# Contracting attention scores and row maxima over all 128 rows of the array, the spare rows zero

### What is the reference?

```python
x = x + attn_a(layernorm(x))      # windowed attention, 16 heads of 8, and a latent path
x = x + ffn(layernorm(x))         # causal attention, 16 heads of 8, then an MLP of 512
x = x + attn_b(layernorm(x))      # attention over channels
x = x + ffn(layernorm(x))         # causal attention again

# inside each causal attention
a = jnp.einsum('bhqd,bhkd->bhqk', q, k) * hd ** (-0.5)
a = jax.nn.softmax(jnp.where(mask, -1000000000.0, a), axis=-1)
out = jnp.einsum('bhqk,bhkd->bhqd', a, v)
```

### Which lines change?

The row tiles grow from 74 to 128 partitions. The two rows of maxima and of ones move from 72 and 73 to 126 and 127. Rows 64 to 127 of both pairs of tiles are cleared at the start, one pair by VectorE and the other by GpSimd, and the transfers of the ones wait for that. The loads then write rows 0 to 71 as before. Rows 72 to 125 stay zero for the whole kernel. The maxima contract rows 0 to 125, the scores rows 0 to 127.

```diff
-ROWS = KROWS + 2
+TOP = P - 2
-        QA = [sb(f"q_rows{i}", [ROWS, CPB, G, CH], BF16) for i in range(2)]
-        KA = [sb(f"k_rows{i}", [ROWS, G, S], BF16) for i in range(2)]
+        QA = [sb(f"q_rows{i}", [P, CPB, G, CH], BF16) for i in range(2)]
+        KA = [sb(f"k_rows{i}", [P, G, S], BF16) for i in range(2)]
...
+        s_spare = [sem(f"spare_rows{i}_cleared") for i in range(2)]
...
+        def clear_spare(memset, i):
+            memset(KA[i][BD:P, :, :].rearrange("p g t -> p (g t)").bitcast(F32), 0.0).then_inc(s_spare[i], 1)
+            memset(QA[i][BD:P, :, :, :].rearrange("p c g t -> p (c g t)").bitcast(F32), 0.0).then_inc(s_spare[i], 1)
...
                     mm = nc.tensor.matmul(bank[:, at + k:at + k + w],
-                                          QA[g.par][0:KROWS, qb // HQ, j, qb % HQ * P:(qb % HQ + 1) * P],
-                                          KA[g.par][0:KROWS, j, k0 + k:k0 + k + w], start=(at + k) % 512 == 0,
+                                          QA[g.par][0:TOP, qb // HQ, j, qb % HQ * P:(qb % HQ + 1) * P],
+                                          KA[g.par][0:TOP, j, k0 + k:k0 + k + w], start=(at + k) % 512 == 0,
...
+            clear_spare(v.memset, 0)
             in_turn(D_RING, core(), side())
...
             for i in range(2):
+                sp.wait_ge(s_spare[i], 2)
+            for i in range(2):
                 for j in range(G):
                     for h in range(2):
-                        sp.dma_start(KA[i][KROWS:ROWS, j, h * CH:(h + 1) * CH], k_ones[:, :]).then_inc(s_ones, 16)
+                        sp.dma_start(KA[i][TOP:P, j, h * CH:(h + 1) * CH], k_ones[:, :]).then_inc(s_ones, 16)
...
-                sp.dma_start(QA[g.par][KROWS:ROWS, half, :, :].rearrange("r j (q t) -> r (j q) t", t=P),
+                sp.dma_start(QA[g.par][TOP:P, half, :, :].rearrange("r j (q t) -> r (j q) t", t=P),
                              nrow[half][:, :]).then_inc(s_rows[half], 16)
...
             link(g_.memset(loc_t[:, :], 0.0))
+            clear_spare(g_.memset, 1)
+            pool.wait_ge(s_spare[1], 2)
             root("a0", nscale[:, tiles_of(0)], spread[:, tiles_of(0)])
```

### What does the profiler show before the change?

How to read it: one execution, slowest core, us unless ns; L and a number is a source line. 1 busy time by engine, 2 the same in 40 slices (tenths; PEclk the granted TensorE clock), 3 DMA queues, 4 the chain that set the end, 5 groups by cost and what they waited for, 6 DMA issues and landing times.

```text
span 1076.4 us, 16936 instructions
## 1 busy us (share of the span) xinstructions
PE 939.9 (87%) x6769; PEld 469.0 (44%) x6769; DVE 677.7 (63%) x1199; ACT 506.3 (47%) x936; POOL 100.7 (9%) x114
## 2 busy tenths in 40 slices
PE   5699899898988999988898988888989898899957
PEld 2356465453424333434544334345443343443335
DVE  6485756765786776765646747756467577466333
ACT  3234254462444665535345654443357544356721
POOL 5012200030003000010010300100103001000010
PEclk9899799997979999979999989889999997899988
DMA  3514311114101031100000041101000400010000
GB/s 107 121 44 128 106 46 46 45 46 123 46 18 29 23 113 35 45 1 23 23 23 23 2 126 35 30 0 24 23 24 20 126 23 23 7 40 24 20 1 20
DMA packets 54750, 47.96 MB, mean 45 GB/s; under 512 B 7624, under 2 KB 54416, under 8 KB 54544
## 3 DMA queue, kind: packets, MB, share of 16 engines
q1 hardware_dynamic: 52816, 46.33, 15.8%
q10 hardware_dynamic: 1856, 0.55, 0.2%
HBM read 32.81 MB, written 13.63 MB: 43 GB/s over the span
## 4 chain that ended last, share of the span: by engine, by line
PE 51%; DVE 23%; issue 16%; DMA 3%; ACT 2%; SPq 2%; ACTq 1%; POOL 1%; POOLq 0%; DVEq 0%
DVE neg_max L1102 11%; PE pv_bank L498 11%; PE max_bank L447 9%; PE score_bank L474 8%; PE max_bank L454 3%; PE score_bank L479 3%; DMA k_rows<-qk_parts 2%; PE max_bank L520 2%; PE max_bank L705 2%; PE max_bank L721 2%; PE max_bank L660 2%; DVE stats L1115 1%; SPq L1456 1%; PE score_bank L510 1%; PE score_bank L528 1%
## 5 line engine op out<-in xcount | busy, mean ns | idle before, releaser
L888 ACT ACTIVATE probs<-score_bank 128x512 f32<-128x512 f32 (+1 forms) x728 | 398.9, 581 | 426.0 <-PE score_bank L479 301.3
L1102 DVE TENSOR_REDUCE neg_max<-max_bank 128x4 f32<-128x1024 f32 (+7 forms) x416 | 425.8, 1046 | 230.5 <-PE max_bank L454 229.0
L447 PE MATMUL max_bank<-k_rows,q_rows 72*128 72x256 bf16 (+3 forms) x1024 | 235.1, 329 | 69.0 <-DVE neg_max L1102 43.8
L474 PE MATMUL score_bank<-q_rows,k_rows 74*128 74x512 bf16 (+3 forms) x1056 | 269.8, 322 | 2.0 <-ACT probs L888 0.7
L498 PE MATMUL pv_bank<-probs,v_all 128*9 128x512 f32 (+3 forms) x2112 | 220.0, 491 | 0.8 <-ACT probs L888 0.5
L474 PEld LDWEIGHTS score_bank<-q_rows,k_rows 74*128 74x128 bf16 x1056 | 92.2, 101 | 176.5 <-issue 78.5
L447 PEld LDWEIGHTS max_bank<-k_rows,q_rows 72*128 72x128 bf16 x1024 | 86.0, 102 | 166.8 <-DVE neg_max L1102 73.4
L1518 POOL TENSOR_TENSOR nscale<-spread,neg_half 128x8 f32<-128x8 f32 x12 | 19.8, 1650 | 765.7 <-DVE spread L1310 419.9
L454 PE MATMUL max_bank<-causal_n,ident_b 128*128 128x128 bf16 (+1 forms) x448 | 90.7, 238 | 0.0
L479 PE MATMUL score_bank<-causal_t,ident_b 128*128 128x128 bf16 (+2 forms) x352 | 87.0, 247 | 0.0
L454 PEld LDWEIGHTS max_bank<-causal_n,ident_b 128*128 128x128 bf16 x448 | 45.4, 103 | 49.2 <-issue 10.8
(11 more groups left out here) (209 smaller groups left out, 788.9 us busy)
## 6 DMA issues: line engine op xcount, KB each, us to landing
q_rows<-qk_parts SPq DMA_DIRECT2D x144, 96.0 KB
k_rows<-qk_parts SPq DMA_DIRECT2D x144, 96.0 KB
qk_parts<-qk_split SPq DMA_DIRECT2D x24, 384.0 KB, 3.8
qk_parts<-qk_split SPq DMA_DIRECT2D x12, 256.0 KB, 3.9
b_qkv_w<-L_attn_b_w_qkv SPq DMA_DIRECT2D x1, 1536.0 KB, 7.6
x<-L_attn_a_x SPq DMA_DIRECT2D x2, 512.0 KB, 5.6
out<-x SPq DMA_DIRECT2D x2, 512.0 KB, 3.2
q_rows<-neg_max_rows SPq DMA_DIRECT2D x48, 8.0 KB
```

What stands on the lines that cost most here:

```text
L447: mm = nc.tensor.matmul(bank[:, at + k:at + k + w], QA[g.par][0:KROWS, qb // HQ, j, qb % HQ * P:(qb % HQ + 1) * P], KA[g.par][0:KROWS, j, ...
L474: mm = nc.tensor.matmul(bank[:, at:at + nq], KA[g.par][:, j, kb * P:(kb + 1) * P], QA[g.par][:, c, j, q0 - c * CH:q0 - c * CH + nq], start ...
L888: nc.scalar.activation(PR[:, half + heads[0]:half + heads[0] + nh, 0:nq], bank[:, 0:nh * nq].rearrange("p (h q) -> p h q", h=nh), ACT.Exp, ...
L1102: v.tensor_reduce(nmax[:, heads[0]:heads[0] + nh, qb], src[:, :, 0:nk], AX.X, ALU.max, negate=True).then_inc(D_RING.empty, 1)
```

### How long did it take before?

| what | value |
|---|---|
| time, median of 3 runs (lowest to highest) | 1082.85 us (1075.75 to 1085.97) |
| the profiled execution's own time | 1078.2 us |
| its span | 1076.4 us |
| TensorE matmuls busy | 939.9 us (87%), 6769 instructions |
| VectorE busy | 677.7 us (63%) |
| ScalarE busy | 506.3 us (47%) |
| GpSimd busy | 100.7 us (9%) |
| mean granted TensorE clock | 0.923 |

### Did it help?

New time over old: 0.969, so faster.

The changed kernel takes 1049.07 us (median of 4 runs, 1047.06 to 1052.38) against 1084.41 us for the kernel before (median of 4 runs). The ratio of after to before is 0.969, 95% interval 0.963 to 0.975: 3.1% faster. The profiled execution has a span of 1045.8 us (before 1076.4) and a mean granted clock of 0.960 (before 0.923).

The account below looks back on a forecast made before the run. The prediction took TensorE to bound the kernel, busy 939.9 us of a span of 1076.4. Its terms summed as 1082.85 + 1 (start-up) - 27 (clock), about 1057 us, range 1028 to 1087.

Parts of the forecast that it names:

- Rows cost nothing in a matmul by itself: 2080 changed matmuls keep their price, term 0: 72 rows by 512 columns took 403 ns, 128 rows 406 ns.
- A busy array that stays at 1.2 GHz shows that its filled share counts: TensorE at 259 to 271 us, busy yet at clock 0.50: suggests filled rows count, zero rows included; otherwise 1083 us.
- Half of the 166 us at 1.2 GHz goes back to full clock: TensorE's slow stretches over the span: 83 us of work shrink to 42 if the array's filled share counts.
- A third of what the clock gives is lost to waits on VectorE, so 27 us: Of the shrinkage from 83 us to 42, a third goes to VectorE waits, leaving about 27 us saved.
- The added start-up work costs 0 to 1 us: Start: four clears of 2.5 us each and later transfers of ones, ending before the first store; 0 to 1 us.
- The way to the other side: only idle gaps move the clock, and the start shifts them badly, 1096 us: Rival: busy stretch was chance; clears and later ones delay the first score tile, giving 1096 us; chance of slower 0.08.

### Why was the prediction right?

The main cause of the measured 3.1% (1084.41 to 1049.07 us) is TensorE's clock. A matmul that contracts more rows costs nothing more, but the array gets its full clock back sooner after a pause, or keeps it through one, and then everything on TensorE is faster. TensorE's time at 1.2 GHz fell from 166.1 to 83.7 us; from 160 to 1000 us its stretches went from 19, of up to 13.7 us, to 8 of 3.4 us. With all of the change but the wider contraction the kernel's ratio to before was 0.996 (0.991 to 1.002). In a kernel that does nothing but bursts of matmuls, with rests between in which VectorE clears memory, 40 matmuls of 512 columns took 17.25 us with 74 rows and 11.2 to 11.4 us with 128, each after the same pause of 13.0 us.

Point by point:

- *Rows cost nothing in a matmul by itself.* Right. In the bursts a matmul of 512 columns at full clock takes 379 ns with 74 rows and with 128; the 1024 matmuls of the maxima did not grow but fell from 235.1 to 225.4 us. The Trainium skill, TensorE: Matmul & The Clock Gate, section Why this matters for your kernels, says of small contractions that a matmul on 32 rows alone takes the time of one on 128. At one clock this case agrees: at 1.2 GHz the matmuls of the bursts start 0.43 us apart with 32 rows as with 128. Over a whole burst after a pause of 13.0 us it does not, 17.24 us with 32 rows against 11.19 us with 128, as the clock differs.
- *A busy array that stays at 1.2 GHz shows that its filled share counts.* Right, and this was the step on which all hung. Before, a stretch of 12 us was busy in all of its 12.00 us at a clock of 0.50, 7.68 us of it on 72 or 74 rows. That one stretch could not tell few rows from chance; the bursts could. The Trainium skill, TensorE: Matmul & The Clock Gate, section Part 1: The HAM clock gate, puts the clock down to how busy the array has been. The traces say that being busy is not enough: bursts of 74, 64 and 32 rows, with no gap in them, stayed at 0.50 for 17 us and more.
- *Half of the 166 us at 1.2 GHz goes back to full clock.* 82.4 of 166.1 us did, but the half was an estimate without a row behind it, so its coming out is luck: with only the scores on 128 rows it was 43.2 us, with both on 94 and 96 rows 37.2 us. It is also an average over places that behave unlike each other. Between 160 and 1000 us, where the changed maxima and scores run throughout, 119.5 us became 27.3. In the first 160 us 30.7 us became 41.0, and the last stage kept its 13.7 us. The largest stretch left in the first part, some 14 us from 119 us on, has 7.0 us of matmuls on 32 rows that the change leaves as they are; the one at the end comes after a wait of 8.4 us for VectorE. Why the early part has more of it now stays open: with the same start-up work it had 30.7 us with only the scores on 128 rows and 44.4 us with both on 94 and 96, in one execution of each.
- *A third of what the clock gives is lost to waits on VectorE, so 27 us.* Too much by a little. 82.4 us at double speed are 41.2 us, and the span fell by 30.6 us, so a quarter was lost: 4.6 us, as in parts of these stretches TensorE was idle in any case, and 6.0 us that came back as idle time, 3.4 us of them as waits of the maxima's matmuls for a free bank (the wait rows below). The forecast of 1057 us was 8 us above the time. Of these, 3.6 us are this term; most of the rest is scatter, as the medians lie 35.3 us apart and the two profiled executions 30.7 us.
- *The added start-up work costs 0 to 1 us.* Right in the sum, with a wrong term: each clear was put at 2.5 us and took 1.76 to 1.80 us. GpSimd's first root starts 0.2 us later, and the first tile of maxima starts at 33.5 us, before it was 34.3 us.
- *The way to the other side: only idle gaps move the clock, and the start shifts them badly, 1096 us.* It did not come about, and its first half is refuted. Pauses matter: after 2.32 us without work the clock fell under 74 rows, and without a pause 74 rows kept it. But under 128 rows it stayed after the same pause, and the clock also falls with no pause at all. The channel attention, which the change does not touch, twice runs 32 matmuls of one column each, on 128 rows; before and after, both times, the clock fell within 0.9 us of their end, for 3.4 us (rows below). They contract all 128 rows already, so the change cannot mend that. And the start moved nothing, as the ratio of 0.996 with all but the wider contraction shows.

The first of these two places, before and then after. First the matmuls of one column (start us, us, instruction, count), then TensorE in the windows over them and behind them (busy time and count, granted clock, DMA share, GB/s):

```profile
551.70 3.68 PE L754 MATMUL max_bank<-one,pv_t 128*128 128x1 f32 x32
...
551.70:555.20 3.50, 3.50 (x34) 1.00 0.16 32
555.30:558.70 3.40, 3.40 (x16) 0.50 0.00 0
```

```profile
537.99 3.68 PE L761 MATMUL max_bank<-one,pv_t 128*128 128x1 f32 x32
...
538.00:541.50 3.50, 3.50 (x34) 1.00 0.17 40
542.30:545.60 3.30, 3.30 (x17) 0.50 0.00 0
```

Waits of TensorE, in us in total, times, and longest; before, then after:

```profile
PE max_bank L447 <- DVE neg_max L1102: 43.8, 53, 2.9
```

```profile
PE max_bank L454 <- DVE neg_max L1109: 47.2, 56, 2.9
```

The share of the change that lies in each part was measured as well: with the scores alone on 128 rows the kernel took 1059.65 us, with the scores on 96 rows and the maxima on 94 it took 1062.73 us. The time follows the clock through all variants, about 8.5 us for each hundredth between 0.913 (1087 us) and 0.960 (1047 us), which also accounts for most of the scatter of one and the same kernel (0.935 and 1067.68 us against 0.920 and 1080.93 us in two runs of the kernel without the wider contraction).

### What carries over to other kernels?

When the row of the granted clock shows stretches at half speed in which TensorE is busy all the time, look at how many rows its matmuls contract; if the tile has spare partitions, clear them once at the start and contract over them all. It costs no matmul time, and it speeds up the matmuls that were not touched as well. What it gives is bounded by half of the time at 1.2 GHz, here 83 of 1084 us, and 35 us of that were had. Look also at what TensorE did before each such stretch: a pause, or a run of matmuls of very few columns, which wider contractions leave as it is. In the bursts 74 rows without a pause kept a clock that was there, so a TensorE that never waits may have less to gain; that was not tried in a kernel.

### What did the runs show of the hardware?

- After a pause of 13.0 us, 40 bf16 matmuls of 512 columns with 128 rows took 11.2 and 11.4 us, with 96 rows 10.9 us, with 74, 64 and 32 rows 17.24 to 17.25 us. As the first work of a trace, 40 with 128 rows took 10.3 and 10.5 us.
- Rows of zeros count like others: 10.31 us with half of 128 rows zero in both operands, as a trace's first burst, against 10.47 us with filled rows.
- 60 matmuls on 74 rows kept the full clock when they followed on 128 rows at once, and lost it when 2.32 us of idle time lay between (24.26 us in place of 13.12 us for 60 with 128 rows); each was run once.
- The clock fell without any idle time behind 32 matmuls of one column on 128 rows (3.68 us), at both places where the kernel has them, before and after the change.
- The granted clock stands at 1.00 from the start of a trace until its first change. In the first burst it reads 1.00 while the first eight weight loads follow each other by 0.43 us, as they do later at 0.50; so the first stretch of a profile should be read by the spacing of the matmuls.
